# A fused four-layer kernel: the FP4 down product one block later, in two halves between gate groups, and the first mixing step at the fourth block

### What is the reference?

```python
def _L1_xattn_ref(Z, kv, decay, W_in, b_in, W_out, b_out, gamma, beta):
    ...
    y = Z + summary
    mu = jnp.mean(y, axis=-1, keepdims=True)
    var = jnp.mean((y - mu) ** 2, axis=-1, keepdims=True)
    return (y - mu) / jnp.sqrt(var + LN_EPS) * gamma + beta

def _L1_ffn_ref(x, gate_up_packed, gate_up_scales, down_packed, down_scales):
    ...
    I = gate_up_packed.shape[0] // 2          # 1408
    w_gu = _dequant_fp4(gate_up_packed, gate_up_scales, GROUP_SIZE)
    w_down = _dequant_fp4(down_packed, down_scales, GROUP_SIZE)
    gate_up = jnp.einsum('bsh,oh->bso', x, w_gu)
    gate, up = (gate_up[..., :I], gate_up[..., I:])
    h = jax.nn.silu(gate) * up
    y = jnp.einsum('bsi,hi->bsh', h, w_down)
    rms = jnp.sqrt(jnp.mean(y * y, axis=-1, keepdims=True) + EPS)
    return y / rms

x = x + jnp.tanh(g_xattn[1]) * _L1_xattn_ref(_layernorm(x, axis=-1), ctx_2048, ...)
x = x + jnp.tanh(g_ffn[1]) * _L1_ffn_ref(_layernorm(x, axis=-1), ...)
```

### What does the change do?

In the last stage, TensorE takes block b's down product after block b+2's first three gate groups (tiles 0 and 1) and after its fourth (tiles 2 and 3), where before it took it after the next block's gate and up products. The last two blocks' down products fall into the next group's block 0. The four ring banks become a ring of three for the gate groups and the transposes, and a bank of its own for the up product. The product silu(gate)*up and the split of h stand between the next block's gate sums on VectorE and ScalarE. The squares of y go to a buffer of their own, squares and the inverse root into the next group's block 0, and the addition of y into its block 1. The first mixing step moves from block 1 to block 3, the second from 2 to 4. The low part of the weights is kept for up and down alone.

```diff
--- before.py
+++ after.py
@@ -914,8 +914,9 @@
     NG = T // (GT * P)
     GB = B // NG
     U = 2
-    USES = 60
-    assert FB * (DB + 1) + GT <= USES and USES % 4 == 0
+    RING = 3
+    USES = FB * DB + GT
+    assert USES % RING == 0
     BLOCK_COLS = 2 * DB * P + D
     CH = 512
     BCH = BLOCK_COLS // CH
@@ -935,13 +936,15 @@
         gamma, beta = m.sbuf("gamma_bc", [P, D]), m.sbuf("beta_bc", [P, D])
         XT = [m.sbuf(f"x3T_{s}", [P, U, DB, GT * P], F32R) for s in ("hi", "lo")]
         H = m.sbuf("h3", [P, 2, GT * P])
+        squares = m.sbuf("y_squares", [P, 2, D])
         gate_s16, gate_s = m.sbuf("gate_scales_f16", [P, FB * DB], F16), m.sbuf("gate_scales", [P, FB * DB])
         HT = [m.sbuf(f"h3_{s}", [P, 2, GT * P], F32R) for s in ("hi", "lo")]
         stats, mv = m.sbuf("ln_stats3", [P, GT, 6]), m.sbuf("mean_var3", [P, GT, 2])
         veps, rstd = m.sbuf("var_eps3", [P, GT]), m.sbuf("rstd3", [P, GT])
         sums = m.sbuf("y_square_sums", [P, GT])
         meps, rrms, grms = m.sbuf("mean_square_eps", [P, GT]), m.sbuf("rms_inverse", [P, GT]), m.sbuf("gated_rms", [P, GT])
-        pR = [m.psum(f"p3R{i}") for i in range(4)]
+        pR = [m.psum(f"p3R{i}") for i in range(RING)]
+        pU = m.psum("p3U")
         pY = [m.psum(f"p3Y{i}") for i in range(GT)]
 
         shift_loaded = m.sem("shift_loaded")
@@ -969,14 +972,25 @@
         x_out = out.rearrange("b (t p) d -> (b t) p d", p=P).rearrange("(g t) p d -> g p t d", t=GT)
 
         def gate_w(part, g, b, up):
-            at = b * BLOCK_COLS + (up * DB + g) * P
+            at = b * 2 * CH + g * P if part else b * BLOCK_COLS + (up * DB + g) * P
             return Wp[part][:, at:at + P]
 
         def down_w(part, b):
-            return Wp[part][:, (b + 1) * BLOCK_COLS - D:(b + 1) * BLOCK_COLS]
+            if part:
+                return Wp[1][:, b * 2 * CH + CH:(b + 1) * 2 * CH]
+            return Wp[0][:, (b + 1) * BLOCK_COLS - D:(b + 1) * BLOCK_COLS]
 
         def ring(use):
-            return pR[use % 4]
+            return pR[use % RING]
+
+        def parity(slot, b):
+            return (slot * FB + b) % 2
+
+        def two_blocks_ago(eng, sem, n, b):
+            if b >= 2:
+                wait_item(eng, sem, n, per=FB, of=b - 2)
+            else:
+                wait_item(eng, sem, n, back=1, per=FB, of=FB - 2 + b)
 
         def value_index(i):
             return i // BCH * (BCH - 1) + i % BCH - 1
@@ -988,6 +1002,12 @@
                     for i in chunks:
                         body(i)
             return stage
+
+        def last_block(body, b):
+
+            if b:
+                return 1, lambda n, slot: body(n, slot, b - 1)
+            return 2, lambda n, slot: body(n, slot, FB - 1)
 
         def first_group(body, b):
 
@@ -1158,21 +1178,24 @@
                     dve.tensor_tensor(XT[1][:, slot, :, t * P:(t + 1) * P], bank[:].rearrange("p (k i) -> p k i", i=P),
                                       XT[0][:, slot, :, t * P:(t + 1) * P].bitcast(F32), ALU.subtract).then_inc(x_lo, 1)
 
-            def hidden(n, slot, b):
-                h = b % 2
-                wait_item(dve, first_ready, n, per=FB, of=b)
-                for g in range(1, DB):
-                    wait_item(dve, group_ready, n, per=FB * DB, of=b * DB + g)
-                    if g > 1:
-                        wait_item(dve, gate_ready, n, per=FB * (DB - 1), of=b * (DB - 1) + g - 2)
-                    dve.scalar_tensor_tensor(out=H[:, h], in0=ring(b * (DB + 1) + g)[:], scalar=gate_s[:, b * DB + g:b * DB + g + 1],
-                                             in1=H[:, h], op0=ALU.mult, op1=ALU.add).then_inc(gate_ready, 1)
-
-            def hidden_2(n, slot, b):
-                h = b % 2
+            def gate_group(n, slot, b, g):
+                h = parity(slot, b)
+                if g == 1:
+                    wait_item(dve, first_ready, n, per=FB, of=b)
+                else:
+                    wait_item(dve, gate_ready, n, per=FB * (DB - 1), of=b * (DB - 1) + g - 2)
+                wait_item(dve, group_ready, n, per=FB * DB, of=b * DB + g)
+                dve.scalar_tensor_tensor(out=H[:, h], in0=ring(b * DB + g)[:], scalar=gate_s[:, b * DB + g:b * DB + g + 1],
+                                         in1=H[:, h], op0=ALU.mult, op1=ALU.add).then_inc(gate_ready, 1)
+
+            def product(n, slot, b):
+                h = parity(slot, b)
                 wait_item(dve, silu_ready, n, per=FB, of=b)
                 wait_item(dve, gu_ready, n, per=FB, of=b)
-                dve.tensor_tensor(H[:, h], H[:, h], ring(b * (DB + 1) + DB)[:], ALU.mult).then_inc(h_ready, 1)
+                dve.tensor_tensor(H[:, h], H[:, h], pU[:], ALU.mult).then_inc(h_ready, 1)
+
+            def h_part(n, slot, b):
+                h = parity(slot, b)
                 wait_item(dve, h_hi, n, per=FB, of=b)
                 dve.tensor_tensor(HT[1][:, h], H[:, h], HT[0][:, h].bitcast(F32), ALU.subtract).then_inc(h_lo, 1)
 
@@ -1184,19 +1207,24 @@
                     dve.scalar_tensor_tensor(out=X[:, slot, t], in0=pY[t][:], scalar=grms[:, t:t + 1], in1=X[:, slot, t],
                                              op0=ALU.mult, op1=ALU.add).then_inc(y_added, 1)
 
-            between = {1: mix_1, 2: mix_2, 3: mix_3, 4: mix_4, 6: mix_6, 7: mix_7, 8: mix_8, 9: mix_9}
+            between = {2: mix_3, 3: mix_1, 4: mix_2, 5: mix_4, 6: mix_6, 7: mix_7, 8: mix_8, 9: mix_9}
 
             early = {1: range(0, 2), 4: range(2, 3), 8: range(3, 4)}
             stages = []
             for b in range(FB):
-                stages.append((1, lambda n, slot, b=b: hidden(n, slot, b)))
+                stages.append(last_block(product, b))
+                stages.append((1, lambda n, slot, b=b: gate_group(n, slot, b, 1)))
+                stages.append((1, lambda n, slot, b=b: gate_group(n, slot, b, 2)))
+                stages.append(last_block(h_part, b))
+                stages.append((1, lambda n, slot, b=b: gate_group(n, slot, b, 3)))
+                if b == 1:
+                    stages.append((2, add_y))
                 stages.append((1, first_group(weights, b + AHEAD)))
                 if b in between:
                     stages.append((0, between[b]))
-                stages.append((1, lambda n, slot, b=b: hidden_2(n, slot, b)))
                 if b in early:
                     stages.append((0, first_chunks(weights, early[b])))
-            run_pipeline(dve.Fori, NG, U, 2, stages + [(0, x_part), (1, add_y), (0, first_chunks(weights, LATER))])
+            run_pipeline(dve.Fori, NG, U, 2, stages + [(0, x_part), (0, first_chunks(weights, LATER))])
 
         @block.gpsimd
         def _(pool):
@@ -1235,47 +1263,42 @@
                     return
                 j = value_index(i)
                 wait_item(pool, whi_ready, j)
-                pool.tensor_tensor(Wp[1][:, i * CH:(i + 1) * CH], value[:, j % 2], Wp[0][:, i * CH:(i + 1) * CH].bitcast(F32),
+                pool.tensor_tensor(Wp[1][:, j * CH:(j + 1) * CH], value[:, j % 2], Wp[0][:, i * CH:(i + 1) * CH].bitcast(F32),
                                    ALU.subtract).then_inc(wlo_ready, 1)
 
 
-            between = {1: rstd_1, 3: shift_x, 4: rstd_2, 8: rstd_3}
+            between = {3: rstd_1, 4: shift_x, 5: rstd_2, 8: rstd_3}
             early = {1: range(0, 2), 4: range(2, 3), 8: range(3, 4)}
             stages = []
             for b in range(FB):
                 stages.append((1, first_group(w_lo, b + AHEAD)))
+                if b == 0:
+                    stages.append((2, rms))
                 if b in between:
                     stages.append((0, between[b]))
                 if b in early:
                     stages.append((0, first_chunks(w_lo, early[b])))
-            run_pipeline(pool.Fori, NG, U, 2, stages + [(1, rms), (0, first_chunks(w_lo, LATER))])
+            run_pipeline(pool.Fori, NG, U, 2, stages + [(0, first_chunks(w_lo, LATER))])
 
         @block.scalar
         def _(act):
             def first_scaled(n, slot, b):
-                h = b % 2
                 wait_item(act, group_ready, n, per=FB * DB, of=b * DB)
                 if isinstance(n, int) and n == 0 and b == 0:
                     act.wait_ge(gate_s_ready, 1)
-
-                if b >= 2:
-                    wait_item(act, h_lo, n, per=FB, of=b - 2)
-                else:
-                    wait_item(act, h_lo, n, back=1, per=FB)
-                    wait_item(act, squared, n, back=1, per=GT)
-                act.activation(H[:, h], ring(b * (DB + 1))[:], ACT.Copy,
+                two_blocks_ago(act, h_lo, n, b)
+                act.activation(H[:, parity(slot, b)], ring(b * DB)[:], ACT.Copy,
                                scale=gate_s[:, b * DB:b * DB + 1]).then_inc(first_ready, 1)
 
             def silu(n, slot, b):
-                h = b % 2
+                h = parity(slot, b)
                 wait_item(act, gate_ready, n, per=FB * (DB - 1), of=b * (DB - 1) + DB - 2)
```

(86 more changed lines are left out.)

### What did one profiled run look like?

The page is one execution under the profiler, slowest core; times in us unless marked ns, Lnnn a source line. Parts: engine busy times, 40 slices in busy tenths (PEclk is TensorE's granted clock), DMA queues, the critical chain, the costliest instruction groups (busy, mean ns, idle before and its releaser), DMA issues. The chain is left out here.

```text
span 2456.6 us, 29060 instructions
## 1 busy us (share of the span) xinstructions
PE 2122.1 (86%) x9458; PEld 1714.4 (70%) x9458; DVE 1764.6 (72%) x2864; ACT 608.8 (25%) x1087; POOL 830.1 (34%) x682
## 2 busy tenths in 40 slices
PE   4565656589999999999999999955889989999998
PEld 3454545368888888888888888844667767777776
DVE  6889896766777677767776777647766766766754
ACT  4444443411111111111111111102322222222222
POOL 4767675633333333333333333323310110110100
PEclk8777777889999999999999999987999999999999
DMA  4243431000000000000000000012110010010000
GB/s 159 94 138 98 132 102 64 18 1 18 18 9 17 17 17 9 18 17 17 9 17 17 17 13 13 9 54 71 36 43 21 23 43 16 29 43 9 26 18 17
DMA packets 55087, 92.85 MB, mean 38 GB/s; under 512 B 4403, under 2 KB 16819, under 8 KB 54980
## 3 DMA queue, kind: packets, MB, share of 16 engines
q1 hardware_dynamic: 54980, 91.62, 11.4%
HBM read 66.41 MB, written 25.20 MB: 37 GB/s over the span
## 5 line engine op out<-in xcount | busy, mean ns | idle before, releaser
L851 POOL TENSOR_TENSOR h_quantised<-h_quantised,rounders 128x512 f32<-128x512 f32 x128 | 165.6, 1294 | 622.1 <-DVE h_quantised L557 622.1
L801 DVE TENSOR_TENSOR h_quantised<-h_quantised,pUp 128x512 f32<-128x512 f32 x128 | 87.8, 686 | 251.6 <-ACT h_quantised L756 251.6
L1168 DVE SCALAR_TENSOR_TENSOR h<-p3R,gate_scales,h 128x512 f32<-128x512 f32 x264 | 198.1, 750 | 70.6 <-ACT h L1266 56.8
L756 ACT ACTIVATE h_quantised<-pGate 128x512 f32<-128x512 f32 x128 | 76.8, 600 | 679.4 <-PE pHT L723 667.5
L111 PE MATMUL pY<-downT_hi,hT_hi 128*128 128x512 f32 x512 | 211.0, 412 | 1.6 <-DVE hT_lo L814 1.6
L111 PE MATMUL pGate<-gate_upT_hi,xT_hi 128*128 128x512 f32 x512 | 202.8, 396 | 1.5 <-DVE xT_lo L819 1.5
L111 PE MATMUL pScores<-q_hi,k_hi 128*128 128x512 f32 x128 | 66.7, 521 | 158.8 <-DVE q_lo L399 126.8
L111 PE MATMUL pY<-downT_hi,hT_lo 128*128 128x512 f32 x512 | 201.3, 393 | 0.0
L111 PE MATMUL pY<-downT_lo,hT_hi 128*128 128x512 f32 x512 | 200.9, 392 | 0.0
L111 PE MATMUL pGate<-gate_upT_lo,xT_hi 128*128 128x512 f32 x512 | 200.2, 391 | 0.0
L111 PE MATMUL pGate<-gate_upT_hi,xT_lo 128*128 128x512 f32 x512 | 200.2, 391 | 0.0
(11 more groups left out here) (170 smaller groups left out, 5130.0 us busy)
## 6 DMA issues: line engine op xcount, KB each, us to landing
x_tiles<-in_x SPq DMA_DIRECT2D x16, 512.0 KB, 3.4
ctx_tiles<-in_ctx SPq DMA_DIRECT2D x16, 512.0 KB, 3.8
ctx_transposed<-in_ctxT SPq DMA_DIRECT2D x16, 512.0 KB, 4.8
w_tiles<-in_gate_up_w SPq DMA_DIRECT2D x16, 512.0 KB, 6.4
x_after_attention<-x_tiles SPq DMA_DIRECT2D x16, 512.0 KB, 7.4
x_tiles<-x_after_attention SPq DMA_DIRECT2D x32, 256.0 KB, 2.7
x_after_mx_ffn<-x_tiles SPq DMA_DIRECT2D x32, 256.0 KB, 2.0
x_groups<-x_after_mx_ffn SPq DMA_DIRECT2D x8, 1024.0 KB, 5.8
```

The lines of the kernel that those rows point to most:

```text
L756: act.activation(V[:, c % 2], pG[c % 2][:], ACT.Silu).then_inc(silu_ready, 1)
L801: dve.tensor_tensor(V_, V_, pU[c % 2][:], ALU.mult).then_inc(h_ready, 1)
L851: pool.tensor_tensor(V_, V_, M[:], ALU.subtract).then_inc(sub, 1)
L1168: dve.scalar_tensor_tensor(out=H[:, h], in0=ring(b * (DB + 1) + g)[:], scalar=gate_s[:, b * DB + g:b * DB + g + 1], in1=H[:, h], op0=ALU.m ...
```

### How fast was the old version?

| | before |
|---|---|
| time, median of 3 (us) | 2457.76 |
| lowest, highest (us) | 2453.95, 2458.05 |
| profiled execution: time, span (us) | 2458.81, 2456.6 |
| granted TensorE clock, mean | 0.935 |
| TensorE matmul busy | 2122.1 us, 86% |
| VectorE busy | 1764.6 us, 72% |
| ScalarE busy | 608.8 us, 25% |
| GpSimd busy | 830.1 us, 34% |
| FP4 stage's matmuls start (first, last) | 1676.8, 2444.4 us |

### What was predicted before the run?

The prediction took the FP4 stage as bound by TensorE except at seams between groups, each costing about 8.6 us. Gaining 6.5 of 8.6, seven times, gives 45 us: 2413 us, between 2396 and 2438.

### Did it help?

The edit saved 2.7% of the run time.

| | before | after |
|---|---|---|
| time, median (us) | 2456.95 | 2391.37 |
| lowest, highest (us) | 2453.95, 2458.05 | 2388.22, 2392.49 |
| ratio, 95% interval | | 0.9733 [0.9716, 0.9750] |
| span of the profiled execution (us) | 2456.6 | 2386.4 |
| mean granted clock | 0.935 | 0.942 |

The kernel is 65.6 us faster, more than the range allowed. The last four lines are read from TensorE's timelines and add up to the difference of the spans: 0.95 - 17.95 - 6 x 8.62 - 1.48 = -70.2 us. That is 4.6 us more than the medians differ by; gains by group are told from the profiled executions. A group's last two down products (24 matmuls, 5.6 us) now lie in the next group's period, the last group's at the end. Like for like, the first group gained 12.4 us and the last, with the last seam in it, 7.1.

A forecast was written before the change was run, and what follows sets the result against it.

The forecast's parts named there:

- the seam between groups: Between groups in the FP4 stage: each seam costs about 8.6 us, of which 6.5 is gained seven times, 45 us.
- the first group: The group that converts weights, in the FP4 stage: should hardly change.
- TensorE's own waits: At each seam: 1.39 us for the first scaling, 1.39 us for a gate sum; waits fall to 1 or 2 us.
- the fall of the clock: After a seam's stops: clock 0.72 for 12 us, worth some 3 us, most of which should go.
- The rival named in the forecast: Ring of three: 0.8 us waiting in each of 88 blocks, 70 us less 45, about 2483 us; chance slower 0.08.

### Why was the prediction right in direction and too small?

The forecast was 2413 us, 45 us less, between 2396 and 2438; the kernel took 2391.4. The direction and the main place of the gain, the seam between groups, were right. Two terms were mis-sized: the seams by 13.8 us, and the first group, put at about nothing, by 12.4. Either miss alone would have left the time inside the range. (These two are read from the profiled executions, which differ by 70.2 us where the medians differ by 65.6.)

**The seam.** The forecast held that a seam cost 8.6 us over a bare 84, that 1 or 2 us of waits and part of the clock loss would stay, and that 6.5 would be gained seven times. Nearly nothing stayed: the six inner periods, from one group's first gate matmul to the next's, fell from 93.19 to 84.57 us, and TensorE's only wait left in them is 0.6 us before a transpose. Six periods gave 51.7 us and the last group 7.1, 58.8 in place of 45. The step that failed took TensorE's own waits (1.39 and 1.39 us) and the fall of the clock as separate prices, of which some would stay. The chain of waits in the kernel before shows one loop instead: last down product, squares, addition of y, store (4.35 us), load (5.78 us), first mixing step, next sums: 22.3 us in which TensorE had 14.0 us of work. With the load out of the way a shorter one sets the pace, from the squares and the addition to the next sums: 11.85 us against 6.5 of work, read in the kernel with the mixing steps moved alone. A change that leaves either loop leaves more than half of the seam.

**The main cause of the gain is that the change cuts both loops, and the seam, 8.6 us of each inner period, is gone; either move alone leaves more than half of it.** With the block's new order alone the periods kept 92.2 us. With the late down products added and the mixing steps at their old blocks they took 99.05, and the kernel 2478.3 us, 19 more than before: VectorE then stood 10.37 us before the first mixing step, until x had been stored and loaded. With the steps moved, but squares and addition in their own group, it took 2426.2 us, with periods of 89.3. With both the periods are 84.6. So the late down products cost 6.9 us a period without the moved steps and gave 4.8 with them. The forecast named both moves but added them up in one sum, which could not have told a change with one of them from a change with both.

**Why the moved steps alone gave nothing.** In the old order of the block, the mixing steps moved alone gave no gain (2467.8 against 2459.1 us). They took the transfers off the chain, but put two mixing steps in neighbouring blocks, with GpSimd's addition of beta between. VectorE's remainder of h (h less its high part, both inputs in SBUF) took 3.94 us in place of 0.69 while the 4.62 us addition ran, and TensorE stopped there for some 1.5 us. In the kernel before it took 3.95 us too, without a stop of TensorE; there no mixing step stood in the next block. With the addition cut to one of its four tiles, the others left out, the same move was worth 10.5 us (2440.8 against 2451.3). The Trainium skill says, in "SBUF — State Buffer", section "Who interferes with whom", that a VectorE instruction with two SBUF inputs contends with a GpSimd instruction that reads SBUF. The trace agrees: the remainder ended 0.55 us after the addition, while the product before it, with one input in PSUM, took its usual 0.68 us. After the change the remainder still took 1.80 to 1.92 us at this place in each of the six inner groups, since two gate sums now stand before it and it starts some 3.3 us into the addition; TensorE shows no wait behind it. That the later down product gives it this room is argued from the order, not shown by a run.

**The first group.** The forecast said that the group which converts weights should hardly change. Like for like it gained 12.4 us (119.4 to 101.4, less 5.6 us of matmuls that moved to the next group). It is bound by VectorE and ScalarE in turn, not by TensorE: in the kernel before VectorE was busy 88.9 of the 119.4 us, and in nearly every block it waited 0.70 us for ScalarE's high part of h and some 1.4 for the first scaling that stood behind it, 21.6 us in the group. With these pieces between the gate sums, VectorE has other work meanwhile: after the change it was busy 90.7 of 101.4 us and waited 3.7 for ScalarE's first scaling. With the order inside the block alone the group already fell to 109.9 us, 9.5 of the 12.4.

**The clock.** The forecast priced the fall of the clock after a seam at 3 us. The clock did fall there, to a mean of 0.72 over 12 us, between the levels of 2.4 and 1.2 GHz, after TensorE had stood still several times; but in the kernel before it cost nothing that the periods show: 93.39 us at a clock of 1.00, 91.87 at 0.96. TensorE waited 6.9 us in the first of these and 3.1 in the second, so the slower matmuls ran inside time that the loop would have left idle. Where the load was off the path, with the mixing steps moved alone, it did cost: 91.47 us at 1.00, 95.13 and 95.55 at 0.95. Two periods of the kernel before, then two of the one with the steps moved:

```profile
core 0: us, PE busy (x) PEld busy (x) DVE busy (x) ACT busy (x) POOL busy (x), PEclk, DMA share, GB/s
1984.80:2078.19 93.39, 86.36 (x369) 66.81 (x368) 65.81 (x104) 26.08 (x47) 9.60 (x9) 1.00 0.09 29
2078.19:2170.06 91.87, 88.65 (x369) 68.97 (x369) 65.91 (x104) 25.01 (x45) 9.60 (x9) 0.96 0.08 30
...
2085.58:2180.71 95.13, 90.27 (x369) 70.14 (x369) 65.94 (x104) 25.43 (x45) 9.62 (x9) 0.95 0.08 29
2180.71:2272.18 91.47, 85.92 (x369) 67.11 (x368) 65.76 (x104) 25.81 (x45) 9.62 (x9) 1.00 0.08 29
```

The two kernels with the addition of beta cut to one tile agree: 92.2 and 92.9 us at 1.00 against 91.7 at 0.96 with the steps in their old place, 89.4 at 1.00 against 91.5 to 91.9 at 0.96 with the steps moved. The Trainium skill, "TensorE: Matmul & The Clock Gate", section "HAM oscillation — how this bites in real kernels", counts throttled time, in its example, at half its length as an addition to the whole. The trace agrees only for the second pair; the first shows no addition.

**The rival named in the forecast**, 0.8 us of waiting in each of 88 blocks by the ring of three, did not come: the six inner periods after hold no wait between blocks. Whether the down product had to be in halves was not tried.

### What carries over to other kernels?

Before adding up an engine's waits at a seam, follow the chain from the engine's last work back to its next, and compare its length with the work that the engine has meanwhile; a second, shorter loop takes over when the first is cut, so a part of a change may be worth little or even cost time by itself and pay beside the other part. A step that waits for a transfer belongs so many blocks behind the issue that no engine's queue stands for it. After a step that another engine slows, leave a block without one: in this kernel two in a row stopped TensorE. In a stage bound by an engine that waits for short answers from another, put its other work between question and answer.

### What did the runs show of the hardware?

- VectorE's operations on one SBUF and one PSUM input kept their length beside GpSimd's 4.6 us addition (the product 0.68 us), while the remainder, on two SBUF inputs, took 3.94 us in place of 0.69.
- The fall of TensorE's clock after short stops was no loss where another chain set the period (93.39 us at 1.00, 91.87 at 0.96), and cost about 4 us a group where the load was off the path (91.47 at 1.00, 95.13 at 0.95).
- The granted clock stayed at 1.00 through all six inner groups of the kernel after, and also where TensorE still waited 1.70, 1.05 and 0.50 us at a seam (squares and addition in their own group, new order, steps moved).
